# Flow attention and its output projection joined in one stage, with keys and values kept node-major

## What was changed

Flow attention and its projection become one stage. k and v are both made node-major straight from the normed input, in two halves of 384 columns with the bias as one more matmul; the transposes of k go. q stays feature-major. Flows of the queries are found by matmuls of 12 columns per node tile, those of the keys by a multiply and a reduce on VectorE per node tile, and both are inverted as 125 x 120 tiles. Spreading is a float32r product of high and low flow rows, still once for the sums and once for the output, only for the query side; it now scales q itself. The masked state of each pair of heads is multiplied into the projection's weights (`folded`), so q times that product gives the projection and q times the state is not made. The second graph layer's fold moves to the mixing stage of the first layer, in the buffers of the fold that is there already. The diff is cut to that; of the flow stage it shows the new lines alone, since the old ones stand above.

```diff
-    turn = [range(0, 2), range(2, 3), range(3, 4), range(4, 6), range(6, 7), range(7, 8)]
+    turn = [range(0, 3), range(3, 6), range(6, 8)]
...
+        wa2 = LogitFold(k, "wa2", ctx, D, 2, 8, 8, lambda u: w2_dram[:, 2 * u:2 * u + 2, :], lambda j, u: att2_dram[j, 0],
+                        lambda u, c, j: k.wa2[:, 2 * u + c, j:j + 1], wa)
+        def both_loads(pool):
+            wa.load(pool)
+            pool.wait_ge(wa.used, 2 * wa.chunks * wa.loads)
+            wa2.load(pool)
...
-            for u in turn[o]:
-                wa.fold(dve, u)
+            for u in turn[o % 3]:
+                (wa if o < 3 else wa2).fold(dve, u)
...
+    order = [("k", h, t) for h in range(2) for t in range(TILES)] + [("q", p, c) for p in range(FC) for c in range(CH)]
+    order += [("v", 0, t) for t in range(6)] + [("t", 0, q) for q in range(3)]
+    for p in range(FC):
+        order += [("v", 0, 6 + p)] * (6 + p < TILES) + [("s", 0, p, c) for c in range(CH)]
+    order += [("v", 1, t) for t in range(DIRECT)] + [("t", 1, q) for q in range(3)]
+    for p in range(FC):
+        order += [("v", 1, DIRECT + p)] * (DIRECT + p < TILES) + [("s", 1, p, c) for c in range(CH)]
+    order += [("m", p, h) for p in range(FC) for h in range(2)] + [("o", o, c) for c in range(CH) for o in range(FC)]
+    at = {name: n for n, name in enumerate(order)}
...
+                sp.wait_ge(s["done"], at["v", 0, TILES - 1] + 1)
+                sp.dma_start(wp, w_p).then_inc(s["p_in"], 16)
+                sp.wait_ge(s["kv"], FC)
+                sp.dma_start(k.xT, x_keep).then_inc(s["x_in"], 16)
...
+                def begin(name):
+                    n = at[name]
+                    if n >= NB:
+                        pe.wait_ge(free[n % NB], n // NB)
+                    return n % NB
+                def node_unit(name, j0, x, r):
+                    _, h, t = name
+                    b = begin(name)
+                    out = ps[0:NT, b, 0:HALF]
+                    for f in range(FC):
+                        if j0 == 0 and t == 0:
+                            pe.wait_ge(s["split"], f + 1)
+                        if t == 0 and f % 2 == 0:
+                            pe.wait_ge(s["w_split"], j0 + f // 2 + 1)
+                        part_f = slice(HALF * f, HALF * f + HALF)
+                        three_passes(nc, out, (k.hi[:, f, tile_cols(t)], k.lo[:, f, tile_cols(t)]),
+                                     (slots[x][:, 0, part_f], slots[x][:, 1, part_f]), f == 0, False)
+                    if j0 == 0 and t == 0:
+                        pe.wait_ge(s["bias_split"], 2)
+                    nc.tensor.matmul(out, ones_r[r:r + 64, 0:NT], kb[r:r + 64, HALF * h:HALF * h + HALF], start=False, stop=True)\
+                        .then_inc(s["done"], 1)
+                def query_unit(p, c):
+                    b = begin(("q", p, c))
+                    if c == 0:
+                        pe.wait_ge(s["w_split"], 6 + p + 1)
+                    wh, wr = high(6 + p), rest(6 + p)
+                    for f in range(FC):
+                        a = slice(P * f, P * f + P)
+                        mm = three_passes(nc, ps[:, b, 0:CW], (wh[:, a], wr[:, a]), (k.hi[:, f, cols(c)], k.lo[:, f, cols(c)]),
+                                          f == 0, f == FC - 1)
+                    mm.then_inc(s["done"], 1)
+                def dots(p):
+                    if p == 0:
+                        none = k.heads2[0:64, 64:64 + TILES * H // 2].unsqueeze(1).broadcast_to([64, 2, TILES * H // 2])
+                        nc.tensor.matmul(dots_ps.rearrange("p t h -> p (t h)").rearrange("p (a n) -> p a n", a=2), k.ones[0:64, 0:NT], none,
+                                         start=True, stop=False, skip_group_check=True)
+                    for t in range(TILES):
+                        mm = nc.tensor.matmul(ps[0:NT, QD, H * t:H * t + H], qT[:, p, tile_cols(t)], clq[:, p, :], start=False,
+                                              stop=(p == FC - 1), skip_group_check=True)
+                    return mm
...
+                def spread(i, p):
+                    if p == 0:
+                        for q in range(3):
+                            taken(pe, ("t", i, q))
                     for c in range(CH):
+                        b = begin(("s", i, p, c))
+                        nc.tensor.matmul(ps[:, b, 0:CW], sel[:, p, :], rows[:, cols(c)], start=True, stop=True).then_inc(s["done"], 1)
+                def state(p):
                     if p >= 2:
                         pe.wait_ge(s["kv_out"], p - 1)
                     for t in range(TILES):
+                        mm = nc.tensor.matmul(ps[:, ROW + p % 2, 0:P], v_node[:, t, P * p:P * p + P], k_node[:, t, P * p:P * p + P],
                                               start=(t == 0), stop=(t == TILES - 1))
                     mm.then_inc(s["kv"], 1)
+                def folded(p):
+                    pe.wait_ge(s["kv_out"], p + 1)
+                    for h in range(2):
+                        b = begin(("m", p, h))
+                        nc.tensor.matmul(ps[:, b, 0:HALF], kvb[:, p, :], wp[:, p, HALF * h:HALF * h + HALF], start=True, stop=True)\
+                            .then_inc(s["done"], 1)
+                for h in range(2):
+                    for t in range(TILES):
+                        node_unit(("k", h, t), 3 * h, h, 0)
                 for p in range(FC):
+                    for c in range(CH):
+                        query_unit(p, c)
+                    if p == 0:
+                        pe.wait_ge(s["summed"], 2 * TILES)
+                        for m in range(FC):
+                            mm = nc.tensor.matmul(ps[:, TMP, 2 * m:2 * m + 2], sumk[:, P * m:P * m + P], k.ones[0:NT, 0:2],
+                                                  start=True, stop=True)
+                        mm.then_inc(s["key_sums"], 1)
+                    else:
+                        if p == 1:
+                            pe.wait_ge(s["columns"], 1)
+                        taken(pe, ("q", p - 1, CH - 1))
+                        dots(p - 1)
+                for t in range(2):
+                    node_unit(("v", 0, t), 12, 0, 64)
+                taken(pe, ("q", FC - 1, CH - 1))
+                dots(FC - 1)
+                dots_const()
+                row(0)
+                for t in range(2, 6):
+                    node_unit(("v", 0, t), 12, 0, 64)
+                turn(0)
+                for p in range(FC):
+                    if 6 + p < TILES:
+                        node_unit(("v", 0, 6 + p), 12, 0, 64)
+                    spread(0, p)
+                pe.wait_ge(s["so"], 1)
+                for p in range(FC):
+                    for t in range(TILES):
+                        mm = nc.tensor.matmul(ps[:, TMP, H * p:H * p + H], k_node[:, t, P * p:P * p + P], kd[:, t, :],
+                                              start=(t == 0), stop=(t == TILES - 1))
+                mm.then_inc(s["kso"], 1)
+                row(1)
+                pe.wait_ge(s["columns"], 2)
+                for p in range(FC):
+                    dots(p)
+                dots_const()
+                for t in range(DIRECT):
+                    node_unit(("v", 1, t), 15, 1, 64)
+                pe.wait_ge(s["exp"], 1)
+                nc.tensor.matmul(ps[0:NT, TMP, 0:TILES * H], k.ones[0:NT, 0:NT], kd[:].rearrange("p t h -> p (t h)"),
+                                 start=True, stop=True).then_inc(s["totals"], 1)
+                turn(1)
+                for p in range(FC):
+                    if DIRECT + p < TILES:
+                        node_unit(("v", 1, DIRECT + p), 15, 1, 64)
+                    spread(1, p)
+                pe.wait_ge(s["p_in"], 16)
+                pe.wait_ge(s["scaled0"], 1)
+                for p in range(FC):
+                    if p == 3:
+                        pe.wait_ge(s["scaled1"], 1)
+                        taken(pe, ("v", 1, TILES - 1))
+                    state(p)
                     if p >= 1:
+                        folded(p - 1)
+                folded(FC - 1)
+                for c in range(CH):
+                    for o in range(FC):
+                        b = begin(("o", o, c))
+                        for p in range(FC):
+                            if o == 0:
+                                pe.wait_ge(s["a_low"], FC * c + p + 1)
+                            if c == 0 and o == 0:
+                                taken(pe, ("m", p, 0))
+                                taken(pe, ("m", p, 1))
+                            a = slice(P * o, P * o + P)
+                            mm = three_passes(nc, ps[:, b, 0:CW], (m_hi[:, p, a], m_lo[:, p, a]), (a_hi[:, p, cols(c)], a_lo[:, p, cols(c)]),
+                                              p == 0, p == FC - 1)
+                        mm.then_inc(s["done"], 1)
...
+                def key_dots(t):
```

(225 more changed lines are left out.)

476 lines of the change are left out of this document (189 added, 287 removed).

## The computation

```python
q, k = sigmoid(q), sigmoid(k)                       # x @ W_qkv + b_qkv, per head
ksum, qsum = k.sum(axis=2), q.sum(axis=2)
sink_incoming    = 1 / (einsum('bhnd,bhd->bhn', q + EPS, ksum + EPS) + EPS)
source_outgoing  = 1 / (einsum('bhnd,bhd->bhn', k + EPS, qsum + EPS) + EPS)
conserved_sink   = einsum(q + EPS, (k * source_outgoing[..., None]).sum(axis=2) + EPS) + EPS
conserved_source = clip(einsum(k + EPS, (q * sink_incoming[..., None]).sum(axis=2) + EPS) + EPS, -1, 1)
kv  = einsum('bhnd,bhne->bhde', k, v * softmax(conserved_source)[..., None] * N)
out = einsum('bhnd,bhde->bhne', q, kv) * sink_incoming[..., None] * sigmoid(conserved_sink)[..., None]
x   = x + sigmoid(2 * (out @ W_proj + b_proj))
```

## The kernel as it stood

| what | value |
|---|---|
| time, median of 3 runs (lowest to highest) | 2909.99 us (2907.48 to 2911.27) |
| span of the profiled execution | 2913.4 us |
| TensorE matmul busy | 2553.9 us (88%) |
| TensorE weight loads busy | 2152.1 us (74%) |
| VectorE busy | 1617.7 us (56%) |
| ScalarE busy | 1009.4 us (35%) |
| GpSimd busy | 477.8 us (16%) |

### Its profile

How to read it: one execution, slowest core, us unless ns; L and a number is a source line. 1 busy time by engine, 2 the same in 40 slices (tenths; PEclk the granted TensorE clock), 3 DMA queues, 4 the chain that set the end, 5 groups by cost and what they waited for, 6 DMA issues and landing times. The chain is left out here.

```text
span 2913.4 us, 34360 instructions
## 1 busy us (share of the span) xinstructions
PE 2553.9 (88%) x12317; PEld 2152.1 (74%) x12317; DVE 1617.7 (56%) x2500; ACT 1009.4 (35%) x1465; POOL 477.8 (16%) x492
## 2 busy tenths in 40 slices
PE   8989899699599679999999979997896796998994
PEld 4669898597599559766577769997896454966883
DVE  8752525754688752132457838886313645317994
ACT  4351301201377232101222246775311303116881
POOL 0020000000144300000000027886000310120003
PEclk9989999899699789979799989999898897899996
DMA  2110600240499621000335564342423001028996
GB/s 61 36 47 1 260 6 28 79 144 13 147 411 423 215 77 33 28 13 8 124 101 155 159 162 124 110 108 67 127 69 88 1 0 66 23 84 345 418 414 192
DMA packets 122386, 361.73 MB, mean 124 GB/s; under 512 B 42471, under 2 KB 58406, under 8 KB 112096
## 3 DMA queue, kind: packets, MB, share of 16 engines
q1 hardware_dynamic: 85394, 256.91, 25.7%
q0 software_dynamic: 18464, 48.02, 5.4%
q10 hardware_dynamic: 18400, 55.09, 5.2%
HBM read 269.08 MB, written 90.83 MB: 124 GB/s over the span
## 5 line engine op out<-in xcount | busy, mean ns | idle before, releaser
L1405 PE MATMUL ps<-g_p_hi,g_h 125*128 125x418 f32 x960 | 270.3, 360 | 21.9 <-DMA g_h<-h_projected 18.4
L1405 PEld LDWEIGHTS ps<-g_p_hi,g_h 125*128 125x128 f32 x960 | 183.4, 191 | 27.5 <-DMA g_h<-h_projected 18.8
L1405 PE MATMUL ps<-e_wh,e_xh 128*128 128x384 f32 (+1 forms) x456 | 167.5, 367 | 7.7 <-DVE e_wl L1581 7.7
L1405 PE MATMUL ps<-g_p_lo,g_h 125*128 125x418 f32 x480 | 171.5, 357 | 0.0
L1405 PE MATMUL ps<-e_wl,e_xh 128*128 128x384 f32 (+1 forms) x456 | 163.0, 357 | 0.0
L1405 PE MATMUL ps<-e_wh,e_xl 128*128 128x384 f32 (+1 forms) x456 | 162.9, 357 | 0.0
L1785 DVE TENSOR_TENSOR e_wl<-e_w,e_wh 128x1536 fp32r<-128x1536 f32 x84 | 145.1, 1753 | 11.1 <-ACT e_wh L1734 11.0
L866 POOL DMA_DIRECT2D wa_w<-in_L_W x16 | 8.9, 556 | 837.8 <-POOLq L180 367.9
L2818 PE MATMUL ps<-g_p,normed 125*128 125x418 f32 x360 | 129.7, 522 | 17.4 <-DVE g_p L2931 17.4
L1581 DVE TENSOR_TENSOR e_wl<-e_w,e_wh 128x2304 fp32r<-128x2304 f32 x48 | 122.3, 2558 | 31.1 <-ACT e_wh L1545 30.9
L1405 PE MATMUL ps<-w_hi,h_hi 128*125 128x384 f32 (+1 forms) x320 | 110.7, 346 | 27.1 <-DVE w_lo L3094 16.6
(11 more groups left out here) (555 smaller groups left out, 6576.7 us busy)
## 6 DMA issues: line engine op xcount, KB each, us to landing
e_w<-in_L_experts SPq DMA_DIRECT2D x84, 768.0 KB, 10.6
e_w<-in_L_experts SPq DMA_DIRECT2D x48, 1152.0 KB, 9.9
expert_rows<-e_y ACTq DMA_DIRECT2D x52, 384.0 KB, 7.0
h_projected<-gp_h ACTq DMA_DIRECT2D x40, 448.0 KB
g_h<-h_projected SPq DMA_DIRECT2D x20, 896.0 KB
expert_rows<-la_zeros ACTq DMA_DIRECT2D x9, 1536.0 KB, 13.8
wa_w<-in_L_W POOLq DMA_DIRECT2D x16, 768.0 KB, 5.8
e_x<-expert_rows SPq DMA_DIRECT2D x28, 384.0 KB, 11.6
```

The source lines that it names most:

```text
L1405: mm = nc.tensor.matmul(out, lhs[a], rhs[b], start=(start and m == 0), stop=(stop and m == 2))
```

## A guess before measuring

TensorE was taken to set the stage's pace: 132 us in place of 190 outside dense products gains 58, less 5 for dense is 53, about 50 after the moved fold, giving 2857 us, between 2826 and 2888.

## Timing with the edit

The edit saved 0.87% of the run time.

The kernel takes 2884.62 us (2881.09 to 2889.13, four runs) against 2910.63 us for the kernel before: a ratio of 0.9913, 95% interval 0.9899 to 0.9927. That is 26 us, where 53 were forecast.

A forecast was written before the change was run, and what follows sets the result against it.

The forecast's parts named there:

- dense products (k, q, v, output): Matmuls of k, q, v and output in the stage: 248 us before, 253 us after, so 5 us more.
- spread of the flows: Spreading flow rows in the stage: 36 float32r products at 0.187 us each take 7 us.
- flows, key sums, states: Some 480 narrow float32 instructions in the stage, at 0.13 us each, take 63 us.
- folded weights and small products: Folding the state into the weights, plus the small rest of the stage: 16 us.
- TensorE idle (start, tail, waits): Stage start and tail at 21 us, plus 25 us allowed for TensorE waits, the first spread waiting for key flows.
- all but the dense products: Everything in the stage except dense products: 132 us in place of 190, a gain of 58 us.
- the forecast's own way to a slower kernel: Mid-stage clock near 0.52, narrow matmuls 0.2 us each, moved fold stalling the first projection: 2925 us; chance of slower 0.04.
- TensorE sets the pace: Over the two stages before, about 438 us, TensorE is busy through nearly all of the stretches read.
- VectorE's key flows: Twenty chained passes, twice, about 0.96 us each, 20 us a time; much hides behind v, but the first spread waits.
- The moved fold: The fold's 30.6 us of VectorE work, moved to another stage, was expected to hide behind matmuls there too.

## Afterwards

### Why the direction was right and the size was half

In this section a group's time is added up from the start of each TensorE instruction to the start of the next, with TensorE's idle time left out, so that the parts sum to the stage (439.1 us before, 414.7 us now).

| part, us | before: forecast's count | before: measured | after: forecast | after: measured |
|---|---|---|---|---|
| dense products (k, q, v, output) | 248 | 257.8 | 253 | 285.8 |
| spread of the flows | | 59.1 | 7 | 14.2 |
| flows, key sums, states | | 66.5 | 63 | 74.2 |
| q times state, transposes of k and of rows | | 31.4 | 0 | 0 |
| folded weights and small products | | | 16 | 22.2 |
| TensorE idle (start, tail, waits) | | 24.4 | 46 | 18.3 |
| all but the dense products | 190 | 181.3 | 132 | 128.9 |

**The main cause of the gain: the spread of the flows.** Before, 54 float32 products (108 instructions) spread flow rows over the features in 59.1 us, and around them the clock fell to 0.57. The changed kernel makes 36 float32r products in 14.2 us, 45 us less. That is more than the whole gain of 26 us, and the new costs below took part of it back. With those 36 put back to float32 and nothing else, the kernel took 2904.30 us in place of 2884.62: 13 to 20 of the 26 us hang on this one form of the product. The other parts of the balance (18 spreads and the product of q with the states left out, the transposes of k, the boundary of the stages) were not tried one by one.

**The step that failed: the dense products were said to cost 5 us more; they cost 28 more.** This alone is 23 of the 27 us that are missing. The forecast took k and v as 760 products of 384 columns at 0.174 us, the bias counted as one more of these, 132 us. The matmuls are as forecast, 0.174 us from start to start, but k and v took 161.2 us, for two reasons. First, the bias product uses 64 of 128 rows, and with it the step from one tile to the next takes 0.63 us in place of 0.35 and a tile 3.7 us in place of the 3.3 of nineteen ordinary steps; over 40 tiles that is 16 us. With a bias stationary filled up to 128 rows the tiles took 9.7 us less and the kernel 2875.78 us, 8.8 us less. Second, tiles at the start of the stage and behind narrow products or waits ran partly at the low clock, the first two for 8.4 and 5.6 us and some later ones for 5.3 to 6.3; that is 13 us. The kernel before had such time too: its dense products took 257.8 us where 248 were counted. The q and output products took 62 us each where 60.6 were reckoned.

**The narrow products were priced at 0.13 us each, at a clock that they do not hold.** The forecast took 480 narrow instructions at the price of the states' 128-column ones in the kernel before, 63 us. They took 74 us: the first query flows and the states 0.11 us each, but the key sums 0.213 and the second query flows 0.186, in a stretch of 53.9 us at a clock of 0.50 to 0.56. This is the second mis-sized term; the forecast's own way to a slower kernel had them at 0.2 us each, and for half of them that came true. With nine tenths of those 240 left out the kernel took 2844.48 us: 216 instructions were worth 40.1 us, 0.186 us each, where the forecast's price would make it 28. The Trainium skill (TensorE: Matmul & The Clock Gate, Part 1) says that the clock's gate follows how busy the engine has been, half rate by default and full rate under sustained activity. This trace differs if busy is read as the profile counts it: TensorE was busy for 25.60 of 25.60 us at 0.50.

**The price doubles with the low clock, and it is not saved by moving the instructions.** Placed among value tiles the same key sums took 0.13 to 0.15 us and the query flows 0.11, but the value tiles beside them took up to 6.4 us in place of 3.7, and the kernels came to 2887.41 and 2881.91 us, no better than 2884.62. Streaming seven copies of the 12 columns changed neither the 25.6 us nor the clock of 0.50. The Trainium skill (TensorEngine Tiling (Array Packing), Instruction Overhead) says that a matmul of one column takes as long as one of 60. That one price covers 12 and 84 columns alike, 0.213 us each, agrees in kind, but 84 lies beyond the page's range. What in the narrow products lets the clock fall remains open.

**Two smaller terms were too low, and the allowance for waits was too high.** The spread took 14.2 us and not 7: where no value tile lies between them, the spreads come every 0.50 to 0.55 us, at the pace of VectorE, which takes as long for each, and not every 0.187 us. Folding weights, constants, key rows and the turns were put at 16 us and took 22. Against that, start, tail and waits were put at 46 us and TensorE was idle for 18.3, only 9 of it between start and tail. So all that is not dense came to 129 us where 132 were forecast, but by luck: three terms that were 25 us too low (this spread, the folding, the narrow products) met one that was 28 too high.

**What held.** TensorE sets the pace nearly throughout, and VectorE's key flows took 1.99 us a tile and hide behind the value tiles, save for 3 us of waits in the first spread. The moved fold shows no cost: the work before the stage did not grow by a microsecond beyond a lag that stood there already. In sum, the stage outside the dense products fell from 181 to 129 us, 52 in place of 58, and the dense ones took 28 us more in place of 5: 24 us.

### What to carry to other kernels

Price a matmul at the clock that its own stretch will have: a block of narrow float32 products cost 0.19 to 0.21 us each where the same instruction between dense products cost 0.11. Do not expect to win that back by interleaving or by wider products: here the dense neighbours paid what the narrow ones saved, and seven times the columns changed nothing. What helped was fewer instructions; another form of the narrow products was not tried. And give an accumulating bias the full 128 rows, padded with zeros, if its tile's other products have them.

### What I had not expected of the hardware

- A product of 64 rows between products of 128 lengthened a tile at the full clock by 0.38 us (3.72 against 3.34 us with 128 rows), 40 times in this stage. Its weight loads wait 9.9 us for nothing that the profile shows; with 128 rows that wait is gone.
- TensorE busy for all of a stretch of 25.6 us was granted 0.50 throughout, with 12 and with 84 columns per matmul alike.
- Twenty narrow instructions behind a dense tile can run at the full clock's price, 2.2 us, and the fall of the clock is then seen in the dense tile that follows (5.2 us in place of 3.7).
